# State-space block with a routed feed-forward layer: first chunk column by column, the order of the weight loads, and a routing with fewer VectorE operations

### What does this kernel compute?

```python
x = u                                   # (4, 2048, 256)
# block 1: selective state-space layer, 512 channels, 16 states each
n = layernorm(x)
xs, z = split(n @ W_in.T + b_in)
dbc = xs @ W_x.T + b_x                  # 16 of delta, 16 of B, 16 of C
delta = softplus(dbc[..., :16] @ W_dt.T + b_dt)
for t in time:                          # h: 512 x 16 per sequence
    h = h * exp(delta[t] * -exp(A_log)) + xs[t] * delta[t] * B[t]
    y[t] = sum(h * C[t])
x = x + ((y + xs * D) * silu(z)) @ W_out.T + b_out
# block 2: 4 experts that share Wi and Wo, each with a rank-4 addition
n = layernorm(x)
scores = softmax(n @ Wg.T + bg)
two best experts e with their scores w_e        # top_k, k = 2
x = x + sum_e w_e * relu(n @ Wi.T + (n @ A_e.T) @ B_e.T) @ Wo.T
```

### What does the change do?

1. The first chunk's input comes in two halves, followed by the identity, half of w_in and b_in; the other weights follow in three groups, the last of them behind the loads of block 1's rows in step 1 of chunk 0.
2. The first step of chunk 0 goes column by column: TensorE spreads a column of dt and of dx, ScalarE copies dt, makes the decay and copies dx out of PSUM, VectorE multiplies straight from PSUM and scans, GpSimd multiplies each column for step 1.
3. The first layer norm of chunk 1 (statistics on VectorE, roots on ScalarE, Newton on GpSimd) moves from chunk 0's steps into the prologue. GpSimd makes delta and dx of the prologue's second block, and VectorE scales half of the first input.
4. The routing compares logits by their differences, writes one masked array `low` and no longer splits it into two rounded parts on VectorE. ScalarE copies it four times into `pk`; after the transposes a matmul with `neg_low` subtracts the rounded part, and ScalarE reads the bank a second time (I1).
5. Tables move some jobs by a few places.

```diff
-LAST_H = 9
+LAST_H = 6
...
+SECOND = dict(SIDE, act=[[[x for x in part if x not in ("L1 main", "R1 pre")] + LATER.get((s, j), []) for j, part in enumerate(row)]
+                         for s, row in enumerate(SIDE["act"])],
+              dve=[[[x for x in part if x not in LN1] for part in row] for row in SIDE["dve"]],
+              pool=[[[x for x in part if x not in LN1] for part in row] for row in SIDE["pool"]])
...
+        def dx_bank(j):
+
+            return y_ps[:] if j else decay[:, J - 1, :]
...
+        front_loads = ((ident[:], ident_in), (w_in_sb[:, :, 0:DI], w_in[:, :, 0:DI]), (b_in_sb[:], b_in))
...
-            sp.dma_start(xin[:], u[0].rearrange("(t p) d -> p t d", p=P)).then_inc(xin_loaded, 16)
+            sp.dma_start(xin[:, 0:2, :], rows[:, 0:2, :]).then_inc(xin_first, 16)
+            sp.dma_start(xin[:, 2:4, :], rows[:, 2:4, :]).then_inc(xin_loaded, 16)
+            for dst, src in front_loads:
+                sp.dma_start(dst, src).then_inc(w_front, 16)
...
+                    if isinstance(c, int) and c == 0 and s == 1:
+                        for dst, src in later_loads:
+                            sp.dma_start(dst, src).then_inc(w_later, 16)
...
             def spread_first():
...
+                pe.wait_ge(first_delta, 1)
+                spread(decay[:, 0, :], e_dt, 0).then_inc(first_filled, 1)
+                pe.wait_ge(first_dx, 1)
+                spread(dx_bank(0), z_dt, 0).then_inc(first_spread, 1)
+                spread(decay[:, 1, :], e_dt, 1).then_inc(first_filled, 1)
+                spread(dx_bank(1), z_dt, 1).then_inc(first_spread, 1)
+                spread(decay[:, 2, :], e_dt, 2).then_inc(first_filled, 1)
+                for j in (2, 3):
+                    if j == 2:
+                        pe.wait_ge(first_input, 1)
+                        pe.wait_ge(dx_loaded[0], 16)
+                        spread(decay[:, 3, :], e_dt, 3).then_inc(first_filled, 1)
+                    pe.wait_ge(first_input, j)
+                    pe.wait_ge(dx_loaded[0], 16 * j)
+                    spread(dx_bank(j), z_dt, j).then_inc(first_spread, 1)
...
+                if letter == "I" and i == 1:
+
+                    pe.wait_ge(low_hi, q + 1)
+                    pe.matmul(banks[used("I0", c, AHEAD[when])[0]][:], neg_low[:], low_t[:], start=False, stop=True,
+                              skip_group_check=True).then_inc(low_rest, 1)
+                    return
...
+            def keep_dx(j):
+
+                act.wait_ge(first_input, j + 1)
+                nc.scalar.copy(dx_rep[0][:, j, :], dx_bank(j)).then_inc(dx_loaded[0], 16)
...
+                elif letter == "H":
+                    act.wait_ge(low_ready, q + 1)
+                    nc.scalar.copy(pk[:].rearrange("p t a b w -> p (t a) b w"),
+                                   low[:].rearrange("p t a w -> p (t a) w").unsqueeze(2).to_broadcast([P, 2 * TT, 4, NE * LR])
+                                   ).then_inc(freed[used("H0", c, AHEAD[when])[0]], 1)
+                elif letter == "I" and i == 1:
+                    act.wait_ge(low_rest, q + 1)
+                    b, _ = used("I0", c, AHEAD[when])
+                    nc.scalar.activation(low_t[:], banks[b][:], ACT.Identity).then_inc(freed[b], 1)
...
                 if i == 1:
                     v.tensor_reduce(mx[:], lg[:], AX, ALU.max)
-                    v.tensor_tensor(gtp, ..., ALU.is_gt)
-                    last = v.tensor_tensor(eqp, ..., ALU.is_equal)
+                    last = v.tensor_tensor(gap, ..., ALU.subtract)
                 elif i == 2:
-                    v.tensor_tensor(lm[:, :, 0:NE], lgp, mx[:].unsqueeze(2).to_broadcast([P, TT, NE]), ALU.subtract)
-                    last = v.tensor_tensor(eq[:], eqp, tri[:], ALU.mult)
+                    v.tensor_tensor(behind[:, :, 0:NE], logits, mx[:].unsqueeze(2).to_broadcast([P, TT, NE]), ALU.subtract)
+                    last = v.scalar_tensor_tensor(out=gt[:], in0=tri[:], scalar=-TINY, in1=gap, op0=ALU.mult, op1=ALU.is_lt)
...
-                        last = v.tensor_copy(parts_[:, :, :, 0].bitcast(F32R), flat.unsqueeze(2).to_broadcast(both))
-                    else:
-                        last = v.tensor_tensor(parts_[:, :, :, 1], flat.unsqueeze(2).to_broadcast(both), parts_[:, :, :, 0],
-                                               ALU.subtract)
+                    v.tensor_reduce(behind[:, :, NE], own2[:], AX, ALU.add)
+                    shape = [P, 2, TT, NE, LR]
+                    last = v.tensor_tensor(
+                        low[:].rearrange("p t a (e r) -> p a t e r", e=NE),
+                        z[:, :, NE:].rearrange("p t (e r) -> p t e r", e=NE).unsqueeze(1).to_broadcast(shape),
+                        sel[:, 0:2].rearrange("p a (t e) -> p a t e", t=TT).unsqueeze(4).to_broadcast(shape), ALU.mult)
...
+            def first_product(j):
+
+                if j == 0:
+                    dve.wait_ge(b_loaded[0], 64)
+                dve.wait_ge(first_spread, j + 1)
+                last = v.tensor_tensor(hs[0][:, j, :], dx_bank(j), b_rep[:, 0, :], ALU.mult)
+                last.then_inc(first_input, 1)
+                dve.wait_ge(first_input, j + 1)
...
+                if first:
+                    for j in range(J):
+                        pool.wait_ge(dx_loaded[0], 16 * (j + 1))
+                        last = nc.gpsimd.tensor_tensor(hs[1][:, j, :], dx_rep[0][:, j, :], b_rep[:, 1, :], ALU.mult)
+                    last.then_inc(input_ready, 1)
+                    return
```

More of the change, by code:

```diff
@@ L42 @@
 BOUND = 41.0
+TINY = 1.1754944e-38
 PE_SIDE = [
@@ L103 @@
     "H3 post | H4 post | H5 post | H6 post",
[1 row of a table removed]
+    "K2 late |  |  | M0 post",
     " |  | M1 post | Y2 main",
[1 row of a table removed]
+    "K3 late, S3 main |  |  | ",
     " |  |  | ",
@@ L198 @@
     " |  | K1 late, Y0 main | ",
+    " |  | S1 main | ",
     " |  |  | ",
[L200 to L203, removed]
+    " | Y1 main |  | H0 post",
+    "S2 main, H1 post, H2 post | K2 late, H3 post | H4 post | H5 post",
+    "H6 post |  |  | M0 post",
     "K3 late, M1 post |  |  | ",
@@ L415, in bank_jobs @@
                     name = {"Y": "F", "Z": "J"}.get(name[0], name[0]) + name[1]
-                if name[0] in BANK_JOBS and name != "C1":
+                if name[0] in BANK_JOBS and name not in ("C1", "I1"):
                     yield name, when, J * s + j
@@ L426, in freed_at @@
         engine, by = "dve", name
-    elif letter == "C":
-        engine, by = "act", "C1"
+    elif letter in "CI":
+        engine, by = "act", letter + "1"
     elif letter == "E":
@@ L431, in freed_at @@
     elif letter == "H":
-        engine, by = "dve", f"H{LAST_H}"
+        engine, by = "act", "H0"
     else:
@@ L711, in _ @@
         def _(sp):
-            sp.dma_start(xin[:], u[0].rearrange("(t p) d -> p t d", p=P)).then_inc(xin_loaded, 16)
+            rows = u[0].rearrange("(t p) d -> p t d", p=P)
+            sp.dma_start(xin[:, 0:2, :], rows[:, 0:2, :]).then_inc(xin_first, 16)
+            sp.dma_start(xin[:, 2:4, :], rows[:, 2:4, :]).then_inc(xin_loaded, 16)
+            for dst, src in front_loads:
+                sp.dma_start(dst, src).then_inc(w_front, 16)
             for dst, src in first_loads:
                 sp.dma_start(dst, src).then_inc(w_first, 16)
-            for dst, src in later_loads:
-                sp.dma_start(dst, src).then_inc(w_later, 16)
+            for dst, src in raw_loads:
+                sp.dma_start(dst, src).then_inc(w_raw, 16)
             def load_rep(c, m):
@@ L753, in store_rep @@
                 for i in (1, 0) if isinstance(c, int) and c == 0 and pair == 0 else range(2):
+                    if isinstance(c, int) and c == 0 and pair == 0 and i == 0:
+                        sp.wait_ge(first_dx, 1)
                     for kind, src in ((1, z_dt), (0, e_dt)):
@@ L846, in spread_first, with spread @@
             def spread_first():
[L848 to L856, removed]
+                def spread(dst, src, j):
+                    for n in range(4):
+                        mm = pe.matmul(dst[32 * n:32 * n + 32, :], ident[:, 32 * j:32 * j + 32], src[:, 0, :],
+                                       start=True, stop=True)
+                    return mm
+                pe.wait_ge(first_delta, 1)
[13 more added lines that the diff above has]
+                    spread(dx_bank(j), z_dt, j).then_inc(first_spread, 1)
             pe.wait_ge(zeroed, 1)
             warm(WARM)
-            wait_first(pe)
+            wait_front(pe)
             def wait_scans(b):
@@ L915, in job_pe @@
                 elif letter == "C":
+                    if isinstance(c, int) and c < 0:
+                        wait_first(pe)
                     for k in range(M):
@@ L989, in sum_states @@
                 m, k = divmod(s, KG)
+                if isinstance(c, int) and c == 0 and s == 0:
+                    pe.wait_ge(dx_loaded[0], 64)
                 if k == 0:
@@ L1004, in body @@
```

(80 more changed lines are left out.)

125 lines of the change are left out of this document (58 added, 67 removed), and 48 rows, old and new, of tables (ACT_END, ACT_LAST, ACT_SIDE, DVE_SIDE).

### Where does the old version spend its time?

One profiled execution on the slowest core, in us unless ns is written; L12 is line 12 of the kernel. 1 busy time (PEld: TensorE's weight loads), 2 busy tenths in 40 slices (PEclk: granted clock), 3 DMA queues, 4 the chain that ended last, 5 costly groups with the idle time before them and its releaser, 6 DMA issues.

```text
span 1854.0 us, 26281 instructions
## 1 busy us (share of the span) xinstructions
PE 1624.7 (88%) x7052; PEld 830.2 (45%) x7052; DVE 1763.7 (95%) x2060; ACT 1503.9 (81%) x3113; POOL 1714.5 (92%) x649
## 2 busy tenths in 40 slices
PE   6657689998998999889898989989899998988999
PEld 3213244444444444444444444444444444444465
DVE  5999999999999999999999999999999999999951
ACT  4776889888898988889898888979888897988643
POOL 1999999999999999999999999999999999999910
PEclk9767799999999999999999999999999999999999
DMA  6655565655656565554747556574665657475200
GB/s 211 138 137 139 118 154 140 157 129 138 152 107 174 131 166 128 141 141 108 181 116 170 140 129 146 111 185 118 165 143 127 137 118 190 99 167 136 63 7 18
DMA packets 150070, 249.07 MB, mean 134 GB/s; under 512 B 22432, under 2 KB 47264, under 8 KB 149408
## 3 DMA queue, kind: packets, MB, share of 16 engines
q1 hardware_dynamic: 145456, 231.09, 51.0%
q0 software_dynamic: 4464, 16.25, 4.6%
HBM read 188.01 MB, written 42.99 MB: 125 GB/s over the span
## 4 chain that ended last, share of the span: by engine, by line
DVE 35%; PE 18%; issue 17%; POOL 16%; ACT 7%; DMA 2%; SPq 1%; DVEq 0%; POOLq 0%; ACTq 0%
DVE decay L1395 15%; POOL hs L1470 10%; DVE hs L1382 9%; DVE hs L1395 7%; POOL hs L1482 4%; PE bank L914 3%; PE bank L962 3%; ACT decay L1203 3%; PE y_ps L998 2%; PE bank L984 2%; POOL z_dt L1450 2%; PE bank L918 1%; DMA b_rep<-bc_scratch 1%; DVE silu L1282 1%; PE bank L979 1%
## 5 line engine op out<-in xcount | busy, mean ns | idle before, releaser
L1470 POOL TENSOR_TENSOR hs<-dx_rep,b_rep 128x2048 f32<-128x2048 f32 x255 | 1188.9, 4678 | 43.1 <-DVE hs L1411 40.0
L1395 DVE TENSOR_TENSOR_SCAN decay<-decay,state,hs 128x512 f32<-128x512 f32 x640 | 791.5, 1270 | 4.9 <-ACT decay L1203 3.9
L1203 ACT ACTIVATE decay<-dt_rep,a_sb 128x512 f32<-128x512 f32 x1024 | 692.5, 685 | 20.6 <-DVE dx_rep L1409 1.8
L1395 DVE TENSOR_TENSOR_SCAN hs<-decay,state,hs 128x512 f32<-128x512 f32 x384 | 485.8, 1265 | 1.3 <-ACT decay L1203 0.8
L1482 POOL TENSOR_TENSOR hs<-hs,c_rep 128x1024 f32<-128x1024 f32 x192 | 476.5, 2482 | 6.0 <-ACT state L1217 5.8
L1382 DVE TENSOR_TENSOR hs<-decay,c_rep 128x1024 f32<-128x1024 f32 x320 | 383.7, 1199 | 0.0
L998 PE MATMUL y_ps<-hs,nsum 128*32 128x512 f32 x2048 | 292.2, 645 | 53.5 <-POOL hs L1482 44.8
L914 PE MATMUL bank<-xn_t,w_in_sb 128*128 128x512 f32 x512 | 252.6, 622 | 10.3 <-DVE silu L1282 3.5
L962 PE MATMUL bank<-w_i_sb,x_t 128*128 128x512 f32 x492 | 249.6, 631 | 8.2 <-DVE silu L1282 6.9
L984 PE MATMUL bank<-w_o_sb,r_t 128*128 128x256 f32 x944 | 217.0, 383 | 4.7 <-ACT r_t L1186 2.7
L984 PEld LDWEIGHTS bank<-w_o_sb,r_t 128*128 128x128 f32 x944 | 178.8, 191 | 56.2 <-issue 28.5
(11 more groups left out here) (170 smaller groups left out, 1823.9 us busy)
## 6 DMA issues: line engine op xcount, KB each, us to landing
dx_rep<-rep_scratch SPq DMA_DIRECT2D x252, 256.0 KB, 4.7
dt_rep<-rep_scratch SPq DMA_DIRECT2D x252, 256.0 KB, 7.6
b_rep<-bc_scratch SPq DMA_DIRECT2D x256, 64.0 KB, 4.0
c_rep<-bc_scratch SPq DMA_DIRECT2D x256, 64.0 KB, 2.4
rep_scratch<-z_dt SPq DMA_DIRECT2D x64, 256.0 KB, 2.6
rep_scratch<-e_dt SPq DMA_DIRECT2D x64, 256.0 KB, 2.7
e_dt<-z_dt POOLq DMA_DIRECT2D x31, 512.0 KB, 4.6
xin<-in_u SPq DMA_DIRECT2D x16, 512.0 KB, 4.1
```

What stands on the lines that cost most here:

```text
L1203: nc.scalar.activation(decay[:, j, :], dt_rep[m % 2][:, j, :], ACT.Exp, scale=a_sb[:, J * s + j:J * s + j + 1]).then_inc(decay_ready, 1)
L1395: v.tensor_tensor_scan(hs[s % 4][:, j, :] if kept else decay[:, j, :], decay[:, j, :], hs[s % 4][:, j, :], state[:, b, n:n + 1], ALU.mult, ...
L1470: nc.gpsimd.tensor_tensor(hs[s % 4][:], dx_rep[m % 2][:], b_rep[:, k, :].unsqueeze(1).to_broadcast([P, J, T]), ALU.mult).then_inc(input_re ...
```

### What were the times without the change?

| | |
|---|---|
| median of 3 runs | 1857.03 us (1853.15 to 1858.28) |
| time of the profiled execution, its span | 1855.82 us, 1854.0 us |
| busy: VectorE (DVE) | 1763.7 us, 95% |
| busy: GpSimd (POOL) | 1714.5 us, 92% |
| busy: TensorE (PE) | 1624.7 us, 88% |
| busy: ScalarE (ACT) | 1503.9 us, 81% |
| mean granted TensorE clock | 0.959 of full speed |

### What did the forecast say?

GpSimd's own work, some 107.9 of 108.39 us per chunk, was taken as the floor. 1857.0 - 3.5 (head) - 1.1 (Newton group) - 1.5 (routing) = 1850.9, said as 1850.5 for head waits; 8 in 10 between 1843 and 1857.

### Did it help?

About level: a run takes 0.16% less time than it did.

The changed kernel takes 1853.22 us (median of 20 runs, 1848.34 to 1857.40), the kernel before 1856.94 us in the same comparison. The ratio is 0.9984, 95% interval 0.9978 to 0.9990: about 3 us, or 0.16%, faster. The prediction was 1850.5 us (1843 to 1857).

What follows compares the result with a forecast made beforehand.

Steps and rivals of the forecast that it cites:

- The head's terms: First chunk: 3.5 us from GpSimd's earlier first product and 1.1 us from chunk 1's Newton group moved into the prologue.
- the 1.5 us put down for the routing: Steady stage: of VectorE's freed time at most 0.1 us per chunk counts, 1.5 us per run.
- 0.4 for further waits: Head: some waits should go as well, taking the sum from 1850.9 to 1850.5 us.
- By turns the first chunk's start comes 3.5 us earlier: Head: columns overlap at about 2.2 us each; GpSimd's first product ends near 41.5, not 45.0; 1.2 from input halves and early weights.
- GpSimd's own work is the floor of the steady stage: Steady stage: GpSimd's own work fills some 107.9 of 108.39 us per chunk, and the change takes nothing from it.
- the 0.1 us forecast: Steady stage: at most 0.1 us per chunk gained from VectorE's freed time, since GpSimd stands at its floor.
- VectorE is freed of 1.7 us per chunk: Routing: VectorE loses about 3.5 us per chunk and gains about 1.8, freeing 1.7 us, or 27 us per run.
- Chunk 1's Newton group in the prologue saves 1.1 us: Head: 1.1 us of GpSimd work moves into the idle prologue and counts as 1.1 us saved.
- ScalarE's idle time holds the two added passes: Steady stage: ScalarE gains two 128x512 passes of 0.6 us per chunk, which fit in its idle time.
- the strongest way to the other side: Steady stage: longer held banks and ScalarE's added 1.2 us delay decays 0.5 us per chunk, 8 us, about 1859; slower: 0.07.
- Tail: 0.: Tail: VectorE's shorter chain pays for the second pass through PE and ScalarE, so 0 us change.

Runs made afterwards that it cites:

- the head's part alone: Kernel before with the new load order, input halves, column-by-column first step and chunk 1's layer norm in the prologue, old routing and job tables: 1852.03 us, ratio 0.9980.
- the one with GpSimd relieved: Changed kernel with GpSimd's product with C computed for only half of the 512 rows in four of the sixteen steps: 1844.97 us, ratio 0.9946.

### Why was the prediction right in its direction and too large in its size?

The forecast was 6.4 us less (1856.94 to 1850.5); measured were 3 to 3.7 us less (ratio 0.9984, interval 0.9978 to 0.9990). That is the outcome "within 0.3%", which had a chance of 0.37, and not "faster by over 0.3%", which had 0.56. The main cause of the gain is the earlier start of the scan in the head: the head's part alone took 1852.03 us against 1856.04, ratio 0.9980, and the new routing alone 1857.03 against 1856.04, ratio 1.0002. The head's terms, 4.6 us together, were nearly met; the 1.5 us put down for the routing and 0.4 for further waits did not come.

1. "By turns the first chunk's start comes 3.5 us earlier, 1.2 of them from the loads; the first product of GpSimd ends near 41.5 instead of 45.0." Right. The four products by column end at 40.7 to 41.6 us in four traces, and the first product with C on GpSimd moved from 49.3 to 45.8 us, means of three and four traces (49.11 to 49.39 and 45.18 to 46.09). With the turns undone 2.3 us of it are lost, which leaves 1.2 for the loads and the input halves. Only the cost of a column was off: the last two columns stand 3.0 us apart on GpSimd, not 2.2.

2. "GpSimd's own work is the floor of the steady stage, 107.9 of 108.39 us." This step failed. Both engines showed no idle time, and only GpSimd's work was added up. VectorE's own work was 108.4 us per chunk, GpSimd's 108.15. With 4.3 us per chunk taken from GpSimd in the kernel before, the period stayed at 108.41 to 108.45 us and the time fell by only 2.4 us, 1.8 of them in the first 240 us. VectorE set the pace, and by the measured floors its relief should be worth up to 0.27 us per chunk, against the 0.1 us forecast. This error alone would have made the forecast gain too small; that it came out too large has its cause in step 5.

3. "VectorE is freed of 1.7 us per chunk." Too large: the sum was of durations, and VectorE's spans overlap the next start. From start to start the old routing held the engine for 2.29 us and the new one for 1.17, so 1.12 us. Of these VectorE's period shows 0.54 (108.40 to 107.86 us), as one scan per chunk now waits 0.44 us for a decay that ScalarE makes behind the added matmul and the second reading of the bank. GpSimd then holds the kernel at 108.15.

4. "Chunk 1's Newton group in the prologue saves 1.1 us." On GpSimd it saves 1.0 us (a lead of 5.21 us behind it in place of 4.21), and in the pair of traces with the head's part alone this stayed to the end: a lead of 3.3 us before the group, 4.3 behind it, 4.2 at 240 us and 4.4 at the end. No run moves the group alone, so its share is not shown by itself.

5. "ScalarE's idle time holds the two added passes; the strongest way to the other side is that decays come late, by 0.5 us per chunk." ScalarE has the time, but the passes come at a bad moment: the 0.44 us wait is in every steady chunk, where it fits under GpSimd's 108.15 us. A second wait goes with TensorE's clock. Once per chunk TensorE waits 1.7 us for a bank, in the kernel before 1.9. Behind it the clock stays up, or falls to its lower level for some 3 us, or for 6 to 7; in the last case VectorE waits 0.3 and 0.8 us more and the chunk takes 109.2 in place of 108.2 us. One execution of the changed kernel had 10 such chunks and a span of 1859.0 us; another had one and 1847.6. VectorE's 13 steady chunks together took 1411.3 us before. With the new routing they took 1408.2 and 1408.8 us in two traced executions with one long chunk or none, 1410.3 in one with three, and 1418.6 in the one with ten (the chunk near 790 us, which is long in every traced kernel, not counted among them). So the new routing saves about 3 us where the clock falls briefly and loses up to 7 where it falls long; that these cancel in the median is argued from these four executions and agrees with the ratio of 1.0002 for the routing alone. The risk was named with about the right size and had too small a chance. The Trainium skill, page "TensorE: Matmul & The Clock Gate", section "What's actually happening", says that the gate works on a free-running window, so that the moment of a transition varies between runs; that the same wait of 1.7 us is followed by no fall, a short or a long one agrees with it.

6. "Tail: 0." Nearly right, 84.9 us before and 85.2 after from GpSimd's last product to the end. Other executions, one of each routing, have 86.6 and 86.9 us, with the clock at its lower level for part of the stretch near 1800 us. With the routing alone, GpSimd's last product came 1.7 us earlier than before, and the tail of 86.9 us took that back.

What stays open: what in the new routing makes the clock lower and its falls longer. That it comes with a lower clock is plain: the mean granted clock is 0.956 to 0.958 in the kernels with the new routing, save the one with GpSimd relieved (0.9605, four runs), and 0.961 to 0.962 in those with the old one, and long falls stand in 19 of 65 steady chunks against none of 39. But no run takes TensorE's wait away and leaves the rest, and none takes one of the added passes alone. Nor is it shown that the old job order would take a long fall without a wait; its traces have none that long in the steady stage.

### What carries over to other kernels?

Where two engines both show no idle time, add up the work of each from start to start before naming the floor; here they stood 0.27 us apart in 108. In the steady stage a saving on the slower one alone can be worth no more than that gap, and a saving on the other nothing. Sums of shown durations overstate small VectorE operations, by a factor of two at 16 elements. Time saved once at the start, ahead of a saturated stage, comes through to the end nearly whole: 3.5 to 4.5 us on GpSimd in the head, 3.7 to 4.0 us in the total. An event in the head that shifts by 0.9 us between executions of one head (45.18 to 46.09 us) has to be read from several traces, or from a start within the same trace.

### What did the runs show of the hardware?

- One wait of TensorE of 1.7 us, between busy stretches, came before a fall of the granted clock to its lower level in both executions shown. In other chunks of the same kernel no fall followed it, and where one did, it lasted some 3 us or 6 to 7 us.
- VectorE's operation on 128x16 elements shows 0.16 us and the next starts 0.08 us after it; for a scan of 128x512 it is 1.27 and 1.19 us, for a PSUM write of 128x256 0.41 and 0.33 us. The Trainium skill, page "Perfetto Trace Analysis", section "Optimizing Scalar/DVE Operations", says that the shown latency is about twice the engine's busy time of the fixed part, since half of it overlaps the next instruction; the 0.08 us of 0.16 agree.
- GpSimd's product of 128x2048 shows 4.51 to 5.07 us and mostly takes 4.46 to 4.50 us to the next start. The Trainium skill, page "Perfetto Trace Analysis", section "GPSIMD Engine Instruction", says to time it by the spacing of starts, and the traces agree.
- Every traced kernel has one chunk of 109 to 111 us near 790 us, with a wait of VectorE for a decay of 1.2 to 2.9 us; it is in all variants and changes no comparison.
